# A graph neural network stack on one core: neighbour lists made three graphs ahead, and the first attention's scores made by ScalarE and TensorE

**Trace summary.** How to read it: one execution, slowest core, us unless ns; L and a number is a source line. 1 busy time by engine, 2 the same in 40 slices (tenths; PEclk the granted TensorE clock), 3 DMA queues, 4 the chain that set the end, 5 groups by cost and what they waited for, 6 DMA issues and landing times.

```text
span 1770.0 us, 19879 instructions
## 1 busy us (share of the span) xinstructions
PE 955.1 (54%) x5846; PEld 637.7 (36%) x5862; DVE 1325.9 (75%) x3574; ACT 677.0 (38%) x1118; POOL 1077.8 (61%) x1056
## 2 busy tenths in 40 slices
PE   0000013357754775477645774378546864877477
PEld 0000013155422643264414542264326441734163
DVE  6894635799689986999689968998789548744662
ACT  2100012245433553345433553346334543544343
POOL 0177777775677747774777667775777577740000
PEclk9999996878876886788886887789778888888789
DMA  6143324222632255224532263215421432130000
GB/s 217 61 134 74 96 82 127 51 62 81 212 76 62 48 183 135 54 58 127 167 77 62 66 226 76 62 48 176 131 53 46 121 109 51 50 100 16 0 1 12
DMA packets 95530, 158.80 MB, mean 90 GB/s; under 512 B 20326, under 2 KB 62316, under 8 KB 95340
## 3 DMA queue, kind: packets, MB, share of 16 engines
q0 software_dynamic: 33280, 68.22, 16.1%
q1 hardware_dynamic: 62060, 88.62, 14.9%
HBM read 144.18 MB, written 12.58 MB: 89 GB/s over the span
## 4 chain that ended last, share of the span: by engine, by line
DVE 31%; POOL 22%; PE 18%; issue 16%; ACT 7%; DMA 4%; SPq 1%; POOLq 0%; DVEq 0%; ACTq 0%
POOL gath L395 22%; DVE best L816 4%; PE psA L1125 4%; DVE score L845 4%; PE psB L1218 4%; DVE stats L675 2%; DVE found L775 2%; DVE top L773 2%; ACT hn L528 2%; PE psA L1184 2%; DVE tmp L835 2%; DMA h_rows<-h 1%; PE psB L1094 1%; DMA gath<-h_rows,order 1%; DVE found L758 1%
## 5 line engine op out<-in xcount | busy, mean ns | idle before, releaser
L395 POOL DMA_INDIRECT gath<-h_rows,order x976 | 1005.4, 1030 | 441.0 <-issue 353.4
L816 DVE TENSOR_REDUCE best<-gath 128x128 f32<-128x3200 f32 (+3 forms) x64 | 221.8, 3477 | 110.4 <-DMA gath<-h_rows,order 109.1
L489 ACT ACTIVATE prob<-score,negmax 128x1024 f32<-128x1024 f32 x128 | 147.0, 1148 | 285.6 <-DVE negmax L845 156.8
L1218 PE MATMUL psB<-prob,gz 128*128 128x512 f32 x256 | 146.2, 705 | 172.2 <-ACT gz L499 172.2
L1094 PE MATMUL psB<-ident,hn 128*128 128x128 f32 x192 | 52.1, 427 | 247.2 <-ACT hn L528 230.0
L1125 PE MATMUL psA<-mask,score 128*128 128x512 bf16 x752 | 164.9, 379 | 0.8
L528 ACT ACTIVATE hn<-xs,shift,root 128x128 f32<-128x128 f32 x168 | 66.9, 480 | 216.3 <-DVE shift L688 216.3
L1218 PEld LDWEIGHTS psB<-prob,gz 128*128 128x128 f32 x256 | 50.5, 216 | 262.8 <-ACT prob L489 210.5
L1184 PE MATMUL psA<-gn,probT 128*128 128x128 f32 x1024 | 136.2, 292 | 0.0
L1184 PEld LDWEIGHTS psA<-gn,probT 128*128 128x128 f32 x1024 | 130.4, 207 | 0.7
L1094 PEld LDWEIGHTS psB<-ident,hn 128*128 128x128 f32 x192 | 33.8, 214 | 261.2 <-ACT hn L528 219.9
(11 more groups left out here) (151 smaller groups left out, 2044.3 us busy)
## 6 DMA issues: line engine op xcount, KB each, us to landing
raw<-in_adj_dram SPq DMA_DIRECT2D x64, 512.0 KB, 4.1
kraw<-in_adj_dram SPq DMA_DIRECT2D x64, 512.0 KB, 5.8
gath<-h_rows,order POOLq DMA_INDIRECT x976, 2.6
h<-in_x_dram SPq DMA_DIRECT2D x8, 512.0 KB
h_rows<-h SPq DMA_DIRECT2D x8, 512.0 KB, 8.4
xs<-in_x_dram SPq DMA_DIRECT2D x8, 512.0 KB
hn<-agg_rows SPq DMA_DIRECT2D x8, 512.0 KB, 5.9
out_dram<-xs SPq DMA_DIRECT2D x8, 512.0 KB
```

Source lines behind the costliest of these rows:

```text
L395: return nc.gpsimd.indirect_dma_start(out=dst, out_offset=None, in_=h0_rows[q][:, :], in_offset=bass.IndirectOffsetOnAxis(ap=order[q][:, t ...
L489: nc.scalar.activation(prob[:, t % 2, :], score[:, t % 2, :], ACT.Exp, bias=negmax[:, t:t + 1], scale=-1.0, accum_out=total[:, t:t + 1]).t ...
L816: V.tensor_reduce(out=best[:, t, :], in_=rows.rearrange("p (s c) -> p c s", c=C), axis=AX_X, op=ALU.max).then_inc(reduced, 1)
L1218: last = nc.tensor.matmul(psB[:, cols], gz[:, t % 2, :], prob[:, t % 2, cols], start=(t == 0), stop=(t == T - 1))
```

**Timings so far.**

| what | value |
|---|---|
| median of 3 runs | 1772.61 us (1769.63 to 1774.36) |
| the profiled execution, and its span | 1772.13 us, 1770.0 us |
| VectorE busy | 1325.9 us, 75% of the span |
| GpSimd busy | 1077.8 us, 61% |
| TensorE matmul busy | 955.1 us, 54% |
| ScalarE busy | 677.0 us, 38% |
| VectorE, leaky step of the first attention (L831) | 64 of 1288 ns, 82.4 us |
| VectorE, adding the mask in both attentions (L845) | 128 of about 1215 ns |
| ScalarE, Exp of a score tile (L489) | 128 of 1148 ns |
| ScalarE, copies of the transposed mask (L505) | 64 of 1035 ns, 60.1 us |
| GpSimd, gathers (L395) | 976 of 1030 ns, 1005.4 us |

**Task.**

```
h = relu(layernorm(x))                       # before every layer
x = x + relu(concat(h, max over the first <=25 neighbours of h) @ W0 + b0)
x = x + elu(softmax_over_i(mask(leaky(s1_i + s2_j))) @ (h @ W1))   # first attention
x = x + softmax_over_j(mask(leaky(s1_i + s2_j))) @ (h @ W2.T)      # second attention
x = x + elu(conv(elu(conv(h))))              # mean over edges whose value is 1
```

**Change tried.** The neighbour list of a graph is made three iterations' worth ahead instead of two, into a new buffer `listed`; a small copy (`hand_over`) near the start of an iteration moves it to `order` and releases the gather. The features of graph g+2 are normalised after the projections of the second attention, and their store no longer waits for the reductions. Before the loop, the list of graph 2 is completed too, and three tiles of graph 3 are selected.

In the first attention the transposed mask is no longer made and kept. For each tile, `straight` on TensorE writes the slope-0.2 rows and adds the transposed mask to them in PSUM, `bend` on ScalarE makes the rectified 0.8 part, and VectorE does one step (subtract, with a minimum) in place of two. The projections go to psB in place of psA.

```diff
 def iteration(g, q, left=4):                      # SyncE
+    if left >= 3: load_adj(g + 3, 5); load_adj(g + 3, 6)
...
-        sp.wait_ge(reduced, 8 * g + 8)
-        store_h0(g + 2, q)
+        store_h0(g + 2, q)                        # after load_adj(g + 3, 7)
```

```diff
 # ScalarE
+def bend(g, t):
+    if t >= 2:
+        act.wait_ge(score_ready, 16 * g + t - 1)
+    nc.scalar.activation((tmp, hcT)[t % 2][:, :], psC[:, :], ACT.Relu, bias=colneg[:, t:t + 1]).then_inc(bend_sb, 1)
 def iteration(g, q, left):
-    move_maskT(g)
...
     projections(g, 0)                             # ends with bend(g, 0), then the copy of gn
+    bend(g, 1)
     for t in range(T):
         softmax(g, 0, t)
-        if t >= 1:
-            scale_rows(g, t - 1)
+        if t + 2 < T:
+            bend(g, t + 2)
+        scale_rows(g, t)
...
     projections(g, 1)
+    if left >= 2:
+        normalise0(g + 2, q)                      # was behind split(g, 0)
```

```diff
 # VectorE
+def hand_over(g, q):
+    dve.wait_ge(agg_scattered, 16 * T * (g + 1))
+    V.tensor_copy(order[q][:, :, :], listed[:, :, :]).then_inc(lists_ready, 1)
 def masked(g, layer, t, made=None):
     if layer == 0:
-        (leaky into psA, then psA + maskT)
+        dve.wait_ge(bend_sb, 8 * g + t + 1)
+        dve.wait_ge(line_ps, 8 * g + t + 1)
+        V.tensor_tensor_reduce(out=score[:, t % 2, :], in0=(tmp, hcT)[t % 2][:, :], in1=(psA, psD)[t % 2][:, :],
+                               scale=-1.0, scalar=3e38, op0=ALU.add, op1=ALU.min, accum_out=negmax[:, t:t + 1])
 def iteration(g, q, left):
-    select(g + 2, q, (3, 4), range(0, 8))         # passes 8.. came after reduce(g + 1, 0)
+    select(g + 3, o, (3, 4))
+    hand_over(g, q)
...
-    dve.wait_ge(maskT_sb, 8 * g + T)
-    attention(g, q, 0, ...)
+    attention1(g, q, ...)                         # masked, three select passes, reciprocal, for each tile
...
-    norm(q, left)                                 # before the second attention
+    norm(q, left, coming=left >= 2)               # with the statistics of the features of g + 2
```

```diff
 # TensorE
-def transpose_mask(g): ...
+def straight(g, t):
+    line = (psA, psD)[t % 2]
+    (t == 0: waits for the mask; t == 1: for scores_sb; else: pe.wait_ge(score_ready, 16 * g + t - 1))
+    for h in range(2):
+        nc.tensor.matmul(line[:, COLS[h]], score_w[:, 4, :], hT[:, COLS[h]], start=True, stop=False)
+    for i in range(T):
+        last = nc.tensor.matmul(line[:, i * P:(i + 1) * P], mask[:, i, t * P:(t + 1) * P], ident_bf[:, :],
+                                start=False, stop=True)
+    last.then_inc(line_ps, 1)
 def iteration(g, q, left):
-    transpose_mask(g)                             # before the linear layer's products
...
     project(g, 0)                                 # straight(g, 0) between the columns and the projections
+    straight(g, 1)
     for t in range(T):
+        if t + 2 < T:
+            straight(g, t + 2)
         (prob @ gz of tile t, as before)
```

More of the change, by code:

```diff
@@ L77, in gnn_stack @@
         att_cols = sb("att_cols", [P, 4], F32)
-        score_w = sb("score_w", [P, 4, P], F32)
+        score_w = sb("score_w", [P, 5, P], F32)
         conv_w = sb("conv_w", [P, 4, C], F32)
@@ L102, in gnn_stack @@
         order = [sb(f"order{q}", [P, T, KINDS], U32) for q in range(2)]
+        listed = sb("listed", [P, T, KINDS], F16)
         atleast = sb("atleast", [P, T, KINDS + 1], BF16)
@@ L113, in gnn_stack @@
         mask = sb("mask", [P, T, N], BF16)
-        maskT = sb("maskT", [P, T, N], BF16)
-        onehot = maskT[:, :, :].bitcast(F16)
+        onehot = sb("onehot", [P, T, N], F16)
         hn = sb("hn", [P, T, C], F32)
@@ L152, in gnn_stack @@
         counts = psC[:, 0:T * KINDS].rearrange("p (t c) -> p t c", t=T)
-        psDb = psD[:, :].bitcast(BF16).rearrange("p (h t i) -> p h t i", h=2, t=T)
         consts_ready = sem("consts_ready")
@@ L165, in gnn_stack @@
         dve_turn = sem("dve_turn")
+        act_turn = sem("act_turn")
         pe_turn = sem("pe_turn")
@@ L195, in gnn_stack @@
         mask_ready = sem("mask_ready")
-        maskT_ps = sem("maskT_ps")
-        maskT_sb = sem("maskT_sb")
+        bend_sb = sem("bend_sb")
+        line_ps = sem("line_ps")
         hn_ready = sem("hn_ready")
@@ L317, in _, with iteration @@
                 load_adj(1, t)
+            for t in range(T):
+                load_adj(2, t)
             for t in range(5):
-                load_adj(2, t)
+                load_adj(3, t)
             load_x(1, 1)
             load_agg(0, first=True)
-            def iteration(g, q, left=3):
-                o = 1 - q
+            def iteration(g, q, left=4):
                 if left >= 1:
@@ L327, in iteration @@
                         load_kinds(g + 1, t)
+                if left >= 3:
+                    load_adj(g + 3, 5)
+                    load_adj(g + 3, 6)
                 if left >= 2:
-                    load_adj(g + 2, 5)
-                    load_adj(g + 2, 6)
                     sp.wait_ge(h0T_ps, g + 1)
@@ L333, in iteration @@
                     load_x0(g + 2, q)
-                    load_adj(g + 2, 7)
                 if left >= 3:
+                    load_adj(g + 3, 7)
+                if left >= 2:
+                    store_h0(g + 2, q)
+                if left >= 4:
                     for t in range(3):
-                        load_adj(g + 3, t)
+                        load_adj(g + 4, t)
                 if left >= 1:
@@ L340, in iteration @@
                         load_kinds(g + 1, t)
-                if left >= 2:
-                    sp.wait_ge(reduced, 8 * g + 8)
-                    sp.sem_inc(sp_turn, 1)
-                    store_h0(g + 2, q)
-                if left >= 3:
-                    load_adj(g + 3, 3)
-                    load_adj(g + 3, 4)
+                if left >= 4:
+                    load_adj(g + 4, 3)
+                    load_adj(g + 4, 4)
                 if left >= 1:
@@ L473, in projections @@
                 act.wait_ge(rows_ps, 2 * g + 1 + layer)
-                nc.scalar.mul(rowneg02[:, :], psC[:, :], SLOPE)
+                if layer == 1:
+                    nc.scalar.mul(rowneg02[:, :], psC[:, :], SLOPE)
                 act.wait_ge(columns_ps, 2 * g + 1 + layer)
-                nc.scalar.mul(colneg[:, :], psD[:, 0:T], SLOPE - 1.0).then_inc(scores_sb, 1)
+                nc.scalar.mul(colneg[:, :], psD[:, 0:T], (1.0 - SLOPE, SLOPE - 1.0)[layer]).then_inc(scores_sb, 1)
+                if layer == 0:
+                    act.wait_ge(scores_sb, 2 * g + 1)
+                    act.sem_inc(act_turn, 1)
+                    bend(g, 0)
                 act.wait_ge(proj_ps, 2 * g + 1 + layer)
-                nc.scalar.copy(gn[:, :, :].rearrange("p t c -> p (t c)"), psA[:, :]).then_inc(proj_sb, 1)
+                nc.scalar.copy(gn[:, :, :].rearrange("p t c -> p (t c)"), (psB, psA)[layer][:, :]).then_inc(proj_sb, 1)
             def softmax(g, layer, t):
@@ L560, in split, with iteration @@
                         nc.scalar.copy(parts[:, k, COLS[h]], (rest, tmp)[k - 1][:, COLS[h]]).then_inc(part_sb, 1)
-            def iteration(g, q, left=3):
+            def iteration(g, q, left=4):
                 act.wait_ge(h0T_ps, g + 1)
                 nc.scalar.copy(hT[:, :], psB[:, :]).then_inc(hT_sb, 1)
-                if left >= 1:
-                    move_maskT(g)
                 for h in range(2):
@@ L569, in iteration @@
                     nc.scalar.copy(aggT[:, COLS[h]], psC[:, COLS[h]]).then_inc(aggT_sb, 1)
-                if left == 0:
-                    move_maskT(g)
                 if left >= 1:
@@ L574, in iteration @@
                 projections(g, 0)
+                bend(g, 1)
                 for t in range(T):
                     softmax(g, 0, t)
-                    if t >= 1:
-                        scale_rows(g, t - 1)
-                scale_rows(g, T - 1)
+                    if t + 2 < T:
+                        bend(g, t + 2)
+                    scale_rows(g, t)
                 act.wait_ge(pv_done, 8 * g + T)
@@ L586, in iteration @@
                 projections(g, 1)
+                if left >= 2:
+                    normalise0(g + 2, q)
                 for t in range(T):
@@ L599, in iteration @@
                 nc.scalar.copy(ideg, psC[:, :]).then_inc(ideg_sb, 1)
-                if left >= 2:
-                    normalise0(g + 2, q)
                 if left >= 1:
@@ L622, in _ @@
             turned = psB[:, 0:HALF].rearrange("p (l a c) -> p l a c", l=2, a=2)
-            score_w_v = score_w[:, :, :].rearrange("p (l a) c -> p l a c", l=2)
-            nc.scalar.mul(score_w_v[:, :, 0, :], turned[:, :, 0, :], -1.0)
+            score_w_v = score_w[:, 0:4, :].rearrange("p (l a) c -> p l a c", l=2)
+            nc.scalar.mul(score_w[:, 0, :], turned[:, 0, 0, :], 1.0 - SLOPE)
+            nc.scalar.mul(score_w[:, 2, :], turned[:, 1, 0, :], -1.0)
+            nc.scalar.mul(score_w[:, 4, :], turned[:, 0, 0, :], SLOPE)
```

(166 more changed lines are left out.)

**Predicted.** Two chains of about equal length, GpSimd's gathers and VectorE's work, bound the 191 us iterations. Six iterations save 55 to 60 us, the last two gain slightly, the prologue costs 5: 1,716 us, 1,688 to 1,752 in 8 of 10 cases.

**After the run.** Faster: a run takes 3.0% less time than it did.

The changed kernel takes 1719.01 us (1717.03 to 1720.8, 4 runs) against 1771.71 us for the kernel before (4 runs). The ratio is 0.9701, 95% interval 0.9687 to 0.9716: 52.7 us or 3.0% faster. The profiled execution has a span of 1719.1 us.

What follows compares the result with a forecast made beforehand.

Steps and rivals of the forecast that it cites:

- Two chains of about the same length: Steady iterations: GpSimd's gathers with their pause and VectorE's chain of gather and layers both pace the 191 us.
- GpSimd's pause of 12.05 us at a graph's end: Before the next graph's first gather: early list and features remove the 12.05 us, so GpSimd could run at about 179 us.
- 9 to 10 us in each of six iterations, 181 to 182 us each: Per iteration: falls from 191 us to 181 to 182, saving 9 to 10 in each of six, 55 to 60 us.
- Iteration 0 among the six that gain: First pass of the loop: counted among the six iterations that each save 9 to 10 us.
- 5 us charged for the start: Prologue: 50 us more VectorE work, mostly in waits for the first gather, so only 5 us is charged.
- 5 us for a tile of the first attention on TensorE: First attention: rows 2 to 2.7 us, mask 1, product 1.97 make 5 us per tile, where VectorE took 3.6.
- 42 us for the stage against 38 to 40 before: First attention, column scores to last product: six tiles with start and end take about 42 us, against 38 to 40.
- the 10 us of the forecast: First attention: VectorE idles some 10 us, which eats most of the removed leaky steps, 10 us per graph.
- about 2.5 were forecast: Last two iterations: gain some 5 us from the mask copies and lose half of it in attention.
- 6.5 us of the wait for the linear layer: VectorE's 7.95 us wait: about 6.5 us go, with mask transposes no longer ahead and selection work done there.
- The way to the other side: First attention: TensorE at lower clock, 9 us per tile, iteration some 30 more, kernel near 1,900 us; slower had chance 0.09.

**Why the prediction was right.**

**Main cause.** Two loops of about equal length, GpSimd's gather with a pause of 12 us at a graph's end and VectorE's chain of layers, selections and reductions, paced the kernel at about 192 us per steady iteration. The change shortens both, and the gain is in the combination. The new attention alone gave 9.6 us (1763.41 us), the early lists and features alone 8.5 us (1764.52 us), together they gave 52.7 us (1719.01 us). The marks of the traces show where the time goes (us, averages over iterations 1 to 3; an iteration counts from the start of its first mask build, the first attention from the end of TensorE's column scores to the end of its last product):

| kernel | mask build to column scores | first attention | rest of the iteration | iteration |
|---|---|---|---|---|
| before | 33.0 | 41.3 | 118.1 | 192.3 |
| new attention alone | 30.2 | 35.8 | 125.2 | 191.1 |
| early lists and features alone | 32.3 | 40.7 | 117.2 | 190.2 |
| both, but the store of the features held back | 29.7 | 36.3 | 125.8 | 191.9 |
| both | 29.7 | 36.1 | 118.6 | 184.3 |

With the new attention alone 8.3 us are saved up to the end of the first attention and 7.1 of them are lost again behind it: VectorE waits 6.1 us per iteration for gathered rows there, against 1.3 us before and 0.1 us with both.

**Two chains of about the same length.** The prediction said so, and the two one-sided runs show it. Over iterations 1 to 3 the gather has 14.0% of the chain that ended last in the kernel before, beside VectorE's lines:

```profile
by line: issue 16.5%; POOL gath L395 14.0%; DVE best L816 6.7%; DVE score L845 5.6%; PE psB L1218 5.3%; DMA h_rows<-h 3.1%; DVE stats L675 3.1%; DVE found L775 2.8%; DVE top L773 2.6%; DVE tmp L835 2.5%; ACT hn L528 2.5%; PE psA L1125 1.8%;
```

With the attention alone it has 35%; with the lists and features alone it has none, and GpSimd waits 17.4 us at a graph's end for reductions. With both it has 11.9%:

```profile
by line: issue 14.5%; POOL gath L396 11.9%; DVE best L827 6.2%; PE psA L1149 5.6%; DVE score L858 5.0%; PE psB L1246 3.3%; DVE stats L680 3.2%; DVE found L780 3.0%; DVE top L778 2.7%; DVE tmp L838 2.6%; ACT hn L534 2.6%; PE psA L1180 1.9%; 
```

But the two are no longer level there: GpSimd waits 10.2 us per iteration for reductions (6.5 us before), and VectorE 0.1 us for rows. So VectorE's chain, with TensorE's part in it, is now the longer of the two.

**GpSimd's pause of 12.05 us at a graph's end goes.** It did, to 0.30 us. It had two causes one behind the other: in the changed kernel with the store of the features put back behind the reductions, a pause of 10.69 us came back and the kernel took 1757.95 us; with the new attention and the store early but the list late, a pause of 8.82 us stayed and it took 1749.73 us.

**9 to 10 us in each of six iterations, 181 to 182 us each.** Iterations 1 to 5 gave 24.0 us in the first three and 25.1 us in the last two, 49.1 us, which is what was forecast for five. The first three took 184.3 us on average, 2 to 3 more than forecast, and that they came so close is in part luck: two of the terms below missed in opposite directions. The last two gained more because the work of selection and listing had moved out of them: VectorE's busy time there fell from 163.93 + 149.94 to 141.40 + 98.58 us. The kernel with the lists and features alone shows it too: it gained 12.9 us in these two and 6.5 us in the first three.

**Iteration 0 among the six that gain, and 5 us charged for the start.** This step failed. Iteration 0 begins 33.3 us later and ends 9.2 us later than before (471.70 against 462.46 us), where the forecast was a gain of some 4 us. Windows of both kernels up to iteration 0 and of iteration 0 (columns: window, length, then busy us and count of TensorE, its loads, VectorE, ScalarE and GpSimd, clock, share of DMA, GB/s), before and after:

```profile
0.00:254.75 254.75, 11.80 (x174) 9.23 (x174) 164.52 (x585) 18.22 (x31) 135.14 (x145) 1.00 0.36 108
254.75:462.46 207.71, 116.45 (x722) 78.36 (x724) 164.10 (x442) 84.38 (x141) 146.51 (x144) 0.79 0.34 96
```

```profile
0.00:288.09 288.09, 23.52 (x274) 16.93 (x274) 221.37 (x821) 18.44 (x33) 161.22 (x165) 1.00 0.37 114
288.09:471.70 183.61, 122.27 (x736) 81.25 (x736) 155.79 (x434) 84.11 (x140) 137.23 (x133) 0.83 0.36 105
```

VectorE has 57 us more to do before iteration 0. Up to the end of iteration 0 it is busy 377.16 us in place of 328.62, 48.5 us more, and ends 9.2 us later, so most of it fits into waits, as forecast. But the gathers of graphs 0 and 1 had no pause between them that could be removed. Their last scatters, and the first gather of graph 1, were issued like this, before and after:

```profile
255.62 2.25 POOL L403 DMA_INDIRECT agg_rows<-best,order  x1 [1.81 <-DVE best L816]
258.18 0.98 POOL L395 DMA_INDIRECT gath<-h_rows,order  x1 [0.30 <-issue]
...
434.49 1.11 POOL L403 DMA_INDIRECT agg_rows<-best,order  x1 [0.87 <-DVE best L816]
```

```profile
260.06 0.97 POOL L404 DMA_INDIRECT agg_rows<-best,order  x1 [1.84 <-DVE best L827]
261.34 0.99 POOL L396 DMA_INDIRECT gath<-h_rows,order  x1 [0.30 <-issue]
...
443.66 1.11 POOL L404 DMA_INDIRECT agg_rows<-best,order  x1 [0.87 <-DVE best L827]
```

The first graph ends 4.4 us later and the second 9.2 us later, and the end of iteration 0 moves with it. The lists made sooner are what costs it. With lists still two graphs ahead iteration 0 ended about as before, at 462.57 us with the new attention alone and at 464.04 us with early features besides. With lists three graphs ahead it ended later in every kernel: at 476.55 us with the old attention and at 472.72 us with the store held back.

**5 us for a tile of the first attention on TensorE, and 42 us for the stage against 38 to 40 before.** This step failed, in its sign too. TensorE does set the pace of this stage now, as forecast, but the stage became shorter and not longer: 36.1 us on average over iterations 1 to 3, against 41.3 us before. A tile took 3.93 us where 5 were charged. Its rows took 1.72 us (885.79 to 887.51) where 2 to 2.7 were charged, its mask 0.44 us (887.51 to 887.95) where 1 was charged, and its product 1.78 us (887.95 to 889.73). The rows that the forecast took its prices from had run at a lower granted clock, as a share of full speed: 0.50 for the mask products (466.94 to 468.90) and 0.66 for the rows (491.18 to 493.87). The stage of iteration 2 in both kernels, before and after (columns as above; its clock was 0.80 and is 1.00):

```profile
690.41:732.08 41.67, 20.73 (x49) 8.20 (x48) 35.15 (x64) 13.56 (x26) 32.14 (x32) 0.80 0.41 76
```

```profile
686.94:722.70 35.76, 33.86 (x144) 16.94 (x144) 24.67 (x56) 21.69 (x34) 27.53 (x28) 1.00 0.31 65
```

VectorE is idle 11.1 us in it, which is the 10 us of the forecast. But it was idle 6.5 us there before, so of the 10.5 us that its work shrank by, 5.9 came through, where the forecast let most of it be eaten. The last two iterations gained 11.1 us where about 2.5 were forecast, and this stage accounts for most of that: it fell from 37.8 and 39.6 us to 34.9 us in each. In the last iteration, where nothing is gathered, the new attention alone gave all of the gain: 164.4 us against 167.7 before and 164.8 with both.

**6.5 us of the wait for the linear layer.** In iteration 3, from which the forecast took this wait, it fell by 5.15 us. About 3 us of that is selection work that was moved into it; the layer itself came only 2.0 us sooner after the mask build (14.25 against 16.27 us). In iterations 1 and 2 it came 4.6 and 4.2 us sooner, so 3.6 us on average of the three. The last part shows what took the rest.

**The way to the other side.** It was that TensorE stays at the lower clock in the first attention, and the kernel ends near 1,900 us. TensorE did not stay there. From the row scores to the last product of iteration 3 its granted clock was 0.96 (866.89 to 908.10). Over the whole kernel the product of a tile averaged 610 ns per record against 705 before.

So the two loops and the pause were right, and the closeness of the number is luck: the start and iteration 0 came out about 13 us worse than forecast, the last two iterations about 9 us better, and so 1716 us was close to 1719.01 us.

**What to carry to other kernels.**

When two loops that feed each other are equally long, shortening either one can give almost nothing (here 0.5% and 0.6%) while shortening both gives the whole gain (3.0%); a trial of one half alone does not show that it is worthless. Look at what the idle time of the engine that is not the busiest ends on, because a pause there can be the second loop. When work is moved to the start of a pipeline, charge the first pass for it and leave that pass out of the gain.

**What the runs showed of the hardware.**

Removing work from TensorE made the work behind it slower. Windows over the stretch up to the linear layer's end in iteration 3, of the kernel before and of the kernel after (columns as above; the last but two is the granted clock):

```profile
848.21:857.59 9.38, 7.16 (x72) 5.64 (x72) 8.09 (x19) 7.21 (x8) 7.55 (x7) 0.83 0.73 233
857.59:865.10 7.51, 7.27 (x46) 5.21 (x44) 0.69 (x1) 2.30 (x4) 5.68 (x7) 1.00 1.03 370
```

```profile
842.08:845.12 3.04, 1.94 (x9) 1.54 (x9) 3.04 (x4) 1.01 (x1) 2.73 (x2) 0.50 0.69 197
845.12:856.95 11.83, 11.83 (x44) 8.19 (x44) 8.87 (x30) 1.17 (x2) 9.09 (x10) 0.58 0.89 317
```

Before, the mask transposes kept TensorE busy ahead of the linear layer, the granted clock rose in them, and the layer ran at 1.00 (2.4 GHz). After, the engine came out of waits at 0.50 (1.2 GHz) and the layer ran at 0.58 on average. From its first product to the products with the aggregate it took 854.73 - 845.12 = 9.61 us, against 863.05 - 857.59 = 5.46 us. So 4.15 us of the removed transposes came back in this iteration. In iterations 1 and 2 of the kernel before the same stretch ran at 0.78 and 0.75 and took 6.48 and 6.82 us, so some 3 us came back there. The last iteration of the kernel before is a check: in it the mask transposes stand behind the layer, and the stretch took 9.61 us at 0.50, as in the kernel after:

```profile
1605.58:1615.19 9.61, 9.61 (x28) 6.15 (x28) 0.00 (x0) 0.59 (x1) 0.00 (x0) 0.50 0.00 0
```

The Trainium skill ("TensorE: Matmul & The Clock Gate", What's actually happening) describes two states of this clock, 1.2 GHz when the engine was idle and 2.4 GHz when it was busy; the rows here agree with both levels, 0.50 and 1.00.

The first attention shows the other direction. In iteration 2 of the kernel before TensorE was busy for 20.73 of its 41.67 us, at a granted clock of 0.80; with rows and mask added it was busy for 33.86 of 35.76 us, at 1.00. Work put where the engine had waited was done at the higher clock.
